# Mixer's last stage: gate logits and softmax with tokens on partitions, weights spread back to channels by products with the identity

**Profile.** The page is one execution under the profiler, slowest core; times in us unless marked ns, Lnnn a source line. Parts: engine busy times, 40 slices in busy tenths (PEclk is TensorE's granted clock), DMA queues, the critical chain, the costliest instruction groups (busy, mean ns, idle before and its releaser), DMA issues. The chain is left out here.

```text
span 2969.8 us, 47260 instructions
## 1 busy us (share of the span) xinstructions
PE 2286.4 (77%) x16303; PEld 1177.1 (40%) x16303; DVE 2043.2 (69%) x2698; ACT 952.9 (32%) x1501; POOL 1465.8 (49%) x858
## 2 busy tenths in 40 slices
PE   6529999999999999999999995777188796834182
PEld 5204444444444444444444443533167442313172
DVE  3377888888888888888887883446545684875235
ACT  3304443443444344433433432212212002321051
POOL 1134777778788777877777765101284000001404
PEclk9859999999999999999999997789589898965596
DMA  1100000000000000000000002100322000001312
GB/s 55 35 8 1 1 1 1 2 1 2 1 1 1 28 10 1 1 2 1 1 2 1 1 10 75 54 3 0 68 63 46 3 0 9 0 0 32 103 50 71
DMA packets 105904, 55.08 MB, mean 19 GB/s; under 512 B 49457, under 2 KB 100335, under 8 KB 105711
## 3 DMA queue, kind: packets, MB, share of 16 engines
q1 hardware_dynamic: 103663, 48.26, 6.1%
q0 software_dynamic: 2048, 4.20, 0.5%
HBM read 27.12 MB, written 20.97 MB: 16 GB/s over the span
## 5 line engine op out<-in xcount | busy, mean ns | idle before, releaser
L736 ACT ACTIVATE attention_heads_probs<-attention_heads_ps_s 128x1024 f32<-128x1024 f32 x512 | 524.0, 1024 | 793.3 <-PE attention_heads_ps_s L631 789.2
L787 DVE TENSOR_REDUCE attention_heads_m_parts<-attention_heads_ps_mp 128x2 f32<-128x1024 f32 x512 | 623.8, 1218 | 197.5 <-PE attention_heads_ps_mp L613 196.0
L642 PE MATMUL attention_heads_ps_o<-attention_heads_probs,attention_heads_v 128*64 128x512 f32 x2048 | 506.2, 616 | 0.0
L630 PE MATMUL attention_heads_ps_s<-attention_heads_qhh,attention_heads_khl 128*128 128x512 f32 x1024 | 465.7, 455 | 0.5 <-ACT attention_heads_probs L736 0.5
L631 PE MATMUL attention_heads_ps_s<-attention_heads_qlm,attention_heads_kh 128*128 128x512 f32 x1024 | 412.5, 403 | 0.0
L894 POOL TENSOR_TENSOR attention_heads_sum_p<-attention_heads_sum_p,attention_heads_probs 128x1024 f32<-128x1024 f32 x128 | 355.4, 2777 | 13.0 <-ACT attention_heads_probs L736 1.0
L613 PE MATMUL attention_heads_ps_mp<-attention_heads_khl,attention_heads_qhh 64*128 64x512 f32 x512 | 260.6, 509 | 105.0 <-DVE attention_heads_m_parts L787 102.7
L908 POOL TENSOR_TENSOR attention_heads_pool_tmp<-attention_heads_o_n,keep_o 128x1280 f32<-128x1280 f32 x58 | 137.6, 2372 | 308.5 <-DVE attention_heads_o_n L820 308.5
L802 DVE TENSOR_TENSOR attention_heads_sum_d<-attention_heads_sum_d,attention_heads_probs 128x1024 f32<-128x1024 f32 x128 | 273.7, 2138 | 1.6
L613 PEld LDWEIGHTS attention_heads_ps_mp<-attention_heads_khl,attention_heads_qhh 64*128 64x128 f32 x512 | 95.8, 187 | 444.5 <-DVE attention_heads_m_parts L787 344.8
L613 PE MATMUL attention_heads_ps_mp<-attention_heads_kh,attention_heads_qhh 64*128 64x512 f32 x512 | 260.5, 509 | 0.0
(11 more groups left out here) (352 smaller groups left out, 3406.3 us busy)
## 6 DMA issues: line engine op xcount, KB each, us to landing
zo_dram<-big SPq DMA_DIRECT2D x8, 640.0 KB, 3.3
attention_output_zo_in<-zo_dram SPq DMA_DIRECT2D x16, 320.0 KB, 3.0
attention_heads_qlm<-attention_heads_m_rows SPq DMA_DIRECT2D x256, 0.5 KB
xs_dram<-route_tokens_zeros SPq DMA_DIRECT2D x1, 2560.0 KB
experts_x_in<-xs_dram SPq DMA_DIRECT2D x40, 64.0 KB, 1.8
ys_dram<-experts_y SPq DMA_DIRECT2D x40, 64.0 KB, 1.6
memory_attention_x_in<-L_attn_out_dram SPq DMA_DIRECT2D x16, 128.0 KB, 2.1
x_dram<-attention_inputs_x_n SPq DMA_DIRECT2D x16, 128.0 KB, 1.8
```

Source lines behind the costliest of these rows:

```text
L630: pe.matmul(ps_s[:, t % 2, a, :], khl[head.s][:, keys], qhh[:, block(qb)], start=True, stop=False)
L642: last = pe.matmul(ps_o[a * DH:(a + 1) * DH, :], v[head.s][:, 2 * j + a, :], probs[:, j, a, :], start=j == 0, stop=j == STEPS - 1)
L736: act.activation(probs[:, j], ps_s[:, t % 2], ACT.Exp).then_inc(exp_done, 1)
L787: dve.tensor_reduce(m_parts[:, q, 2 * half:2 * half + 2], ps_mp[:], AX.X, ALU.max).then_inc(mp_free, 1)
```

**Timings so far.**

| what | value |
|---|---|
| time, median of 3 runs | 2978.19 us (2968.97 to 2997.02) |
| profiled execution, its own time and its span | 2971.47 us, 2969.8 us |
| last work of the stage before / first product of this stage | 2460.3 us / 2477.18 us |
| first product / first work of the stage after | 2477.18 us / 2711.42 us |
| stretch 2520 to 2540 us (first loop) of 20 us: PE, DVE, ACT busy, granted clock | 15.40, 17.38, 10.22 us, 0.89 |
| stretch 2650 to 2670 us (second loop) of 20 us: PE, DVE, ACT busy, granted clock | 8.12, 13.44, 2.94 us, 0.50 |
| hidden layer of one block on PE, 16 instructions at the full clock | from 2525.82 us to about 2532.7 us |
| products with one 32-column group each, 2303 to 2319 us (a stage before): granted clock by 4 us | 0.58, 1.00, 0.86, 0.72 |

**Task.**

```python
bn = lambda x: jnp.mean(jnp.abs(x), -1)
gate_features = jnp.concatenate([hidden_states, bn(ms_out), bn(delta_out), bn(v_direct)], -1)
hdn = jax.nn.gelu(gate_features @ fusion_w1 + fusion_b1, approximate=False)
logits = (hdn @ fusion_w2 + fusion_b2).reshape(b, L, h, 3)
wts = jax.nn.softmax(logits, -1)
o = wts[..., 0:1] * ms_out + wts[..., 1:2] * delta_out + wts[..., 2:3] * v_direct
o = o * jax.lax.rsqrt(jnp.mean(o * o, -1, keepdims=True) + 1e-05) * o_norm_w
return o.reshape(b, L, h * dv) @ Wo
...
x = _layernorm(x + _L1_attn_ref(x, ...), axis=-1)
```

**Change tried.** The logits are computed with tokens on the partitions: 32 tokens of `hidden` are the stationary side and the 12 columns of `w2` the moving one, in four 32-column groups of TensorE (`tile_position`). All logits of four blocks (16 tiles of 128 tokens) lie in one bank, and the softmax is taken once per half of the tokens, on tiles of 128 x 192. Each weight is brought back to the 32 channels of its head by a product: the weight column, broadcast to 32 columns, is stationary and the 128 x 128 identity is the moving side, in four column groups. The mean squares and the root go the same way. The second loop now also has the mixing: VectorE multiplies each branch by its spread weight out of a ring of four banks, GpSimd adds the three parts, and the work is spread over steps with two blocks on the way. The loops are written out (no hardware loop), hidden tiles are double, the hidden layer of block n+1 is issued ahead of the logits of block n, and the first product waits for 13 of the weight transfers rather than all 24. Added lines of the diff are below; what they replace is in the kernel above.

```diff
+    NT = TB // P
+    HALF = NB // 2
+    NG = P // 32
+    RING = 4
...
+    w2c = sb("w2c", [P, NK, MH * NJ])
+    b2r = sb("b2r", [P, MH * NJ])
...
+    heads, heads4 = sb("heads", [P, P]), sb("heads4", [P, MH])
+    sizes = [sb(f"sizes{s}", [P, NJ, TB]) for s in (0, 1)]
+    hidden = [sb(f"hidden{s}", [P, NK, TB]) for s in (0, 1)]
+    wts = [sb(f"wts{s}", [P, HALF * NT, MH, NJ]) for s in (0, 1)]
+    top = [sb(f"top{s}", [P, HALF * NT, MH]) for s in (0, 1)]
+    square = [sb(f"square{s}", [P, TB]) for s in (0, 1)]
+    root = [sb(f"root{s}", [P, NT, MH]) for s in (0, 1)]
+    o_n = [sb(f"o_n{s}", [P, TB]) for s in (0, 1)]
+    bn = sb("bn", [P, NT, 8])
+    ps_w = ps("ps_w", [P, RING, TB])
+    ps_l = [ps(f"ps_l{s}", [P, TB]) for s in (0, 1)]
+    ps_ss = [ps(f"ps_ss{s}", [P, TB]) for s in (0, 1)]
+    ps_h = [ps_w[:, 2 * s:2 * s + 2, :] for s in (0, 1)]
+    logits = [ps_l[s][:, 0:HALF * NT * MH * NJ].rearrange("p (t h j) -> p t h j", h=MH, j=NJ) for s in (0, 1)]
+    sums = [ps_ss[s][:, 0:NT * MH].rearrange("p (i h) -> p i h", h=MH) for s in (0, 1)]
+    ps_r, ps_y = ps_l[0], ps_l[1][:].rearrange("p (i d) -> p i d", d=D)
...
+    def at(n):
+
+        return n % B, slice(n // B * TB, n // B * TB + TB)
+
+    def branch(j, n):
+        b, cols = at(n)
+        return (lay.ms[:, b, cols], lay.delta[:, b, cols], lay.v[:, b, cols.start + TAPS[2] - 1:cols.stop + TAPS[2] - 1])[j]
+
+    def part(j, n):
+        b, cols = at(n)
+        return lay.ch[:, 1 + j, b, cols]
+
+    def steps(ahead, at_ahead, middle, last):
+
+        for n in range(-2, NB):
+            if n >= 0:
+                at_ahead(n)
+            if n + 2 < NB:
+                ahead(n + 2)
+            if 0 <= n + 1 < NB:
+                middle(n + 1)
+            if n >= 0:
+                last(n)
...
         @block.sync
         def _(sp):
...
+            sp.dma_start(w1x[:], w1[0:D, :]).then_inc(w1_loaded, 16)
...
+                    sp.dma_start(w1f[h * MD:(h + 1) * MD, j, :], w1[r:r + 1, :].partition_broadcast(MD)).then_inc(w1_loaded, 16)
...
+                sp.dma_start(b1c[:], b1.rearrange("(k p) -> p k", p=P)).then_inc(w2_loaded, 16)
+                sp.dma_start(w2c[:], w2.rearrange("(k p) n -> p k n", p=P)).then_inc(w2_loaded, 16)
+                sp.dma_start(b2r[:], b2.partition_broadcast(P)).then_inc(w_loaded, 16)
...
+        W1_LOADS, W2_LOADS, W_LOADS = 16 * (1 + NJ * MH), 16 * 2, 16 * (2 + MH)
...
         @block.gpsimd
         def _(pool):
...
+            pool.tensor_scalar(heads4[:], heads[:].rearrange("p (h c) -> p h c", c=MD)[:, :, 0], 1.0 / MD, None,
+                               ALU.mult).then_inc(made, 1)
+            for n in range(NB):
+                b, cols = at(n)
+                pool.wait_ge(weighed, BEGUN + NJ * n + 2)
+                pool.tensor_tensor(part(0, n), part(0, n), part(1, n), ALU.add).then_inc(added, 1)
+                pool.wait_ge(weighed, BEGUN + NJ * n + 3)
+                pool.wait_ge(added, BEGUN + 2 * n + 1)
+                pool.tensor_tensor(o_all[:, b, cols], part(0, n), part(2, n), ALU.add).then_inc(added, 1)
...
         @block.tensor
         def _(pe):
...
+            def hidden_sum(n):
+                b, cols = at(n)
+                pe.wait_ge(sizes_made, BEGUN + n + 1)
+                pe.wait_ge(hidden_made, BEGUN + max(n - 1, 0))
+                for k in range(NK):
+                    for j in range(NJ):
+                        half = slice(k * P, (k + 1) * P)
+                        pe.matmul(ps_h[n % 2][:, k, :], w1f[:, j, half], sizes[n % 2][:, j, :], start=j == 0, stop=False)
+                    last = pe.matmul(ps_h[n % 2][:, k, :], w1x[:, half],
+                                     lay.x_t[:, b, cols.start + SHORT - 1:cols.stop + SHORT - 1], start=False, stop=True)
+                last.then_inc(h_done, 1)
+
+            def logit(n):
+                pe.wait_ge(hidden_made, BEGUN + n + 1)
+                for i in range(NT):
...
+                        for g in range(NG):
+                            last = pe.matmul(logits[n // HALF][g * 32:(g + 1) * 32, n % HALF * NT + i].rearrange("p h j -> p (h j)"),
+                                             hidden[n % 2][:, k, i * P + g * 32:i * P + (g + 1) * 32], w2c[:, k, :],
+                                             start=k == 0, stop=k == NK - 1, tile_position=(0, g * 32))
+                last.then_inc(l_done, 1)
+
+            pe.wait_ge(w1_loaded, BEGUN + W1_LOADS)
+            pe.wait_ge(f_scaled, BEGUN + 1)
+            hidden_sum(0)
+            pe.wait_ge(w2_loaded, BEGUN + W2_LOADS)
+            for n in range(NB):
+                if n + 1 < NB:
+                    hidden_sum(n + 1)
+                logit(n)
+
+            def spread_weights(n):
+                for j in range(NJ):
+                    k = NJ * n + j
+                    if k >= RING:
+                        pe.wait_ge(weighed, BEGUN + k - RING + 1)
+                    if n % HALF == 0 and j == 0:
+                        pe.wait_ge(wts_ready, BEGUN + n // HALF + 1)
+                    for i in range(NT):
+                        for h in range(MH):
+                            weight = wts[n // HALF][:, n % HALF * NT + i, h, j:j + 1].broadcast_to([P, MD])
+                            last = pe.matmul(ps_w[h * MD:(h + 1) * MD, k % RING, i * P:(i + 1) * P], weight, kept.ident[:],
+                                             start=True, stop=True, tile_position=(0, h * MD))
+                    last.then_inc(w_done, 1)
+
+            def spread_root(n):
+                pe.wait_ge(root_made, BEGUN + n + 1)
+                pe.wait_ge(o_ready, BEGUN + n)
+                for i in range(NT):
+                    for h in range(MH):
+                        last = pe.matmul(ps_r[h * MD:(h + 1) * MD, i * P:(i + 1) * P],
+                                         root[n % 2][:, i, h:h + 1].broadcast_to([P, MD]), kept.ident[:],
+                                         start=True, stop=True, tile_position=(0, h * MD))
+                last.then_inc(r_done, 1)
+
+            def square_sums(n):
...
+                pe.wait_ge(ss_read, BEGUN + max(n - 1, 0))
+                for i in range(NT):
+                    for g in range(NG):
+                        last = pe.matmul(sums[n % 2][g * 32:(g + 1) * 32, i, :], square[n % 2][:, i * P + g * 32:i * P + (g + 1) * 32],
+                                         heads4[:], start=True, stop=True, tile_position=(0, g * 32))
+                last.then_inc(ss_done, 1)
+
+            def output(n):
...
+                for i in range(NT):
+                    last = pe.matmul(ps_y[:, i, :], o_n[n % 2][:, i * P:(i + 1) * P], wo[:], start=True, stop=True)
...
+            pe.wait_ge(made, BEGUN + 5)
+            pe.wait_ge(o_scaled, BEGUN + 1)
+            steps(spread_weights, spread_root, square_sums, output)
...
         @block.scalar
         def _(act):
...
+            def magnitudes(n):
+                act.wait_ge(h_done, BEGUN + max(n - 1, 0))
+                for j in range(NJ):
+                    last = act.activation(sizes[n % 2][:, j, :], branch(j, n), ACT.Abs)
+                last.then_inc(sizes_made, 1)
+
+            def exps(s):
+                act.wait_ge(shifted, BEGUN + s + 1)
+                act.activation(wts[s][:], wts[s][:], ACT.Exp).then_inc(exp_done, 1)
+
+            magnitudes(0)
+            magnitudes(1)
+            act.wait_ge(w2_loaded, BEGUN + W2_LOADS)
+            for n in range(NB):
...
+                act.wait_ge(l_done, BEGUN + max(n - 1, 0))
...
+                    last = act.activation(hidden[n % 2][:, k, :], ps_h[n % 2][:, k, :], ACT.Gelu, bias=b1c[:, k:k + 1])
...
+                if n + 2 < NB:
+                    magnitudes(n + 2)
+                if n == HALF + 1:
+                    exps(0)
+            exps(1)
+
+            def squares(n):
+                b, cols = at(n)
+                act.wait_ge(added, BEGUN + 2 * n + 2)
+                act.wait_ge(ss_done, BEGUN + max(n - 1, 0))
+                act.activation(square[n % 2][:], o_all[:, b, cols], ACT.Square).then_inc(sq_made, 1)
+
+            def roots(n):
+                act.wait_ge(inverted, BEGUN + n + 1)
+                act.activation(root[n % 2][:], root[n % 2][:], ACT.Sqrt).then_inc(root_made, 1)
+
+            squares(0)
+            for n in range(NB):
+                if n + 1 < NB:
+                    squares(n + 1)
+                roots(n)
...
         @block.vector
         def _(dve):
...
+            dve.wait_ge(w1_loaded, BEGUN + W1_LOADS)
+            dve.tensor_scalar(w1f[:], w1f[:], 1.0 / MD, None, ALU.mult).then_inc(f_scaled, 1)
+            dve.wait_ge(w_loaded, BEGUN + W_LOADS)
+            dve.tensor_scalar(wo[:], wo[:], norm_c[:], None, ALU.mult).then_inc(o_scaled, 1)
+            for s in range(2):
+                flat = wts[s][:].rearrange("p t h j -> p (t h) j")
+                peak = top[s][:].rearrange("p t h -> p (t h)")
```

(127 more changed lines are left out.)

13 lines of the change are left out of this document (removed).

**Estimate beforehand.** VectorE was taken to bound both loops before, TensorE the first loop after. First loop -80, weight wait -5, softmax between loops +5, second loop +11 gave -69 us: 2978 to about 2908 us, range 2875 to 2942.

**After the run.** Faster: a run takes 3.6% less time than it did.

The kernel after takes 2872.35 us (median of 4 runs, 2867.82 to 2878.98) against 2978.36 us; the ratio is 0.9637, with a 95% interval of 0.9602 to 0.9671. The profiled execution took 2871.40 us, its span is 2869.7 us.

What follows compares the result with a forecast made beforehand.

Steps and rivals of the forecast that it cites:

- the sum: Whole stage of about 250 us: -80 - 5 + 5 + 11 = -69 us, so 2978 becomes about 2908 us.
- The first loop: First loop: TensorE becomes the bound, a block costs about 9 us, the loop 72 instead of about 152 us, minus 80.
- Logits: First loop, TensorE: 12 instructions in 5.42 us become 64 short ones, taken as 1.5 us a block.
- clock dips: First loop: a clock that dips now and then is allowed for in the block's cost of about 9 us.
- VectorE bounds it: First loop before the change: one turn takes 16.4 us, with VectorE idle no more than 0.4 to 0.6 us.
- The start: Ahead of the first product: the 16.72 us wait for weights shrinks by about 5, with 13 transfers rather than 24 first.
- The softmax between the loops: Between the two loops: the second half's softmax adds about 5 us.
- the price of TensorE's spreading products: Second loop, TensorE: 96 spreading instructions a block at 0.05 to 0.07 us each, so spreading costs 5 to 6 us.
- What bounds the second loop now: Second loop: TensorE gains 9 to 10 us a block, VectorE needs about 6.5; 10 with handovers, 88 us instead of 77.
- The rival: Second loop: column groups overlap badly, 0.15 us an instruction, 200 us in all, kernel 3020 us; slower by over 1%: 0.03.

**Why the prediction was wrong.**

The direction and most of the gain were forecast, but the time was put at 2908 us (2875 to 2942) and it is 2872.35 us, just below the range. The stage lost 104.6 us where the sum had 69.

**The main cause of the gain** is the first loop, 152.2 to 65.1 us. With tokens on the partitions, the logits of a block are 64 short instructions in 0.66 us of TensorE instead of 12 wide ones in 5.42 us or more, and the softmax leaves VectorE almost wholly (111 us busy in that loop before, 2.75 after). Work taken off VectorE alone gives little of it: in the kernel before, with only the softmax's full-width reciprocal taken out (26.8 us of VectorE's work), the stage got only 5.9 us shorter: TensorE's own round of hidden layer, wait for Gelu and logits took 15.0 to 16.7 us a block and stood right behind VectorE's 16.4. Shorter logits alone were not run; that they would not do either is argued from VectorE's 111 busy us and its rounds of 16.4. With everything kept but the look-ahead reduced (hidden layer not ahead of the logits, one block on the way in the second loop), the stage kept 72 of the 104.6 us. So most comes with the layout, the earlier start, the written-out loops and the sums on GpSimd, which were not taken apart, and 32 us come from the order of work.

**The first loop** was forecast to be bounded by VectorE before and by TensorE after, at 72 us. It is TensorE's now, at 65.1 us, 7 of the 36 us of the error. Logits were put at 1.5 us a block and took 0.66; clock dips were allowed for and the granted clock was 1.00 from 2485 to 2538 us. But the step "VectorE bounds it" was half of the truth, as the run without the reciprocal showed: three of the seven rounds of the kernel before took 17.7 us, with VectorE waiting 1.7 us for logits that ran partly at the lower clock. It did no harm to the sum only because the change took both limits away.

**The start** was forecast to shrink by 5 us with 13 instead of 24 weight transfers ahead of the first product, and shrank by 6.9; VectorE's wait for the weights fell from 16.72 to 11.34 us. **The softmax between the loops** was put at 5 us and took 2.8.

**The step that failed is the price of TensorE's spreading products, in the second loop.** The loop was forecast to grow by 11 us, to 88 us, and it shrank by 13.4, to 66.8 us; that is 24 of the 36 us of the error. (The forecast's 77 us before began at the first inverse; from the end of the first loop, as measured here, it was 80.2.) The price was read as 0.05 to 0.07 us from 16 such instructions in an earlier stage of the same kernel, which took 1.08 us. The row after them and the granted clock of that stretch, in the kernel before:

```profile
2317.00 0.74 PE L1649 MATMUL delta_rule_ps_w<-delta_rule_state,delta_rule_w 128*32 128x128 f32 x4
```

```profile
2316.15:2317.23 1.08, 1.08 (x24) 0.96 (x19) 0.43 (x2) 0.00 (x0) 0.00 (x0) 0.50 0.00 0
```

The next product starts 0.85 us after the first of the 16 (2316.15 to 2317.00), so they cost 0.053 us each, at a granted clock of 0.50. Dividing the whole 1.08 us by 16 charges the end of the last instruction to all of them, but the greater error is the clock: it was a price for the lower level. In the new loop TensorE is busy for 42.7 of 66 us (30.3 of 80 before) at a mean granted clock of 0.88 (0.56 before), and the clock is 1.00 between 2575 and 2597 us. There 96 products start within 2.62 us, 0.027 us each. Where the clock was at 0.50 the kernel after has the old price too, 32 products in 1.71 us, 0.053 us each:

```profile
2549.61 1.93 PE L1929 MATMUL mixer_output_ps_l<-ident,mixer_output_root 128*32 128x128 f32 x32 [3.72 <-ACT mixer_output_root L1989]
2551.32 3.70 PE L1920 MATMUL mixer_output_ps_w<-ident,mixer_output_wts 128*32 128x128 f32 x96
```

TensorE's work for a block was so put at 9 to 10 us and is 5.1 us. One run has the price that was forecast: with the tiles of one head following each other instead of the four heads taking turns, the same products cost 0.058 us each on average at the full clock. TensorE then worked 9.4 us a block, the second loop took 93.7 us where 88 were forecast, and the kernel took 2914.85 us where 2908 were forecast.

The low price also depends on that order. Within one column group an instruction started every 0.11 us in that run; with the four groups in turn four of them start in the same time. The Trainium skill ("TensorE: Matmul & The Clock Gate", section "Part 3: Packing small matmuls — row/col tiling") says that small products placed at different tile positions of the array run at the same time. The traces agree, with 0.11 us in one group and 0.027 us over four. The same page (section "Wait — 56ns, not 53.3ns?") gives 55.6 ns from start to start for 128 columns at 2.4 GHz. Here the measurement differs: a float32 instruction of 128 columns took 0.11 us behind another of its group at the full clock, and the 0.058 us of the run without turns is a mean over groups that overlap.

**What bounds the second loop now** was also taken wrongly: the step was put at TensorE's 9 to 10 us with handovers. It is not TensorE but a chain of handovers: VectorE's last mixing product, two sums on GpSimd of 1.27 us each, ScalarE's squares, and only behind them the root of the block ahead, whose input had been ready 2 us earlier. TensorE waited 2.10 us for it in a step of 7.16 us. With the root put ahead of the squares on ScalarE, TensorE's wait for it over the loop fell from 16.1 to 2.6 us and the stage from 147.2 to 132.7 us. A forecast with the right price of the products and no such wait would have been too low by about 14 us: the price too high and the wait left out partly cancelled, by luck, and the miss of the range by 3 us looks smaller than the error in the mechanism.

**The norm's part** (mean squares, inverse and root with tokens on partitions), put alone into the kernel before, shortened the stage by 30.5 us, all in the second loop (80 to 50 us). In the full change the second loop lost only 13.4 us, since it took over the mixing, which VectorE did in the first loop before. **The rival**, column groups that overlap badly at 0.15 us an instruction, came nowhere near: 0.053 us was the dearest in the kernel after, at the lower clock.

**What to carry to other kernels.**

When a value is the same for a whole group of channels, compute on it with tokens on partitions and spread it back by products with the identity, four column groups in turn; the full-width elementwise passes and reciprocals go, and the spreading costs 2.6 us for 96 instructions. Before a gain is booked to the engine that is busiest, add up the round of the second one with its waits: here removing 26.8 us of the busiest engine's work gave 5.9 us, and shortening both gave 87. Price an instruction from the starts of a long run at the clock that the new stage will have, and look in each in-order queue for a short operation that stands behind one with a late input.

**What the runs showed of the hardware.**

Sixty-four products with 32 stationary and 12 moving columns, four column groups in turn, started within 0.66 us, 0.010 us each, well under the 0.027 us of those with 128 moving columns. With 128 stationary columns a 512-column instruction took 0.43 us at the full clock, thus 0.107 us for each 128 columns. With 32 stationary columns, 128 columns took 0.11 us behind another instruction of the same column group: the narrow stationary side made the instruction no cheaper, and only the overlap of the four groups did. That overlap does not need strict turns: with four tiles of one group in a row, TensorE began the next group's products while the ones ahead were still starting (2607.21 us against 2607.31 to 2607.53 us), and the mean was 0.058 us. Whether the product or its weight load sets the 0.11 us was not tried.

ScalarE's table load took 1.28 us each time Exp and Gelu changed places, 16 times in the first loop before and 4 times after.
